# Scores of two units in one step, probabilities in the scores' place, grouped contexts in one bank, and each constant waited for at its first use

## What was changed

The kernel takes up to two units in one score step: both units of a token half of G, and both token halves of S or C. The second unit goes into the other half of each score bank. The exponential is written over the scores that were transposed, so `pT` is gone and `su` has six slots instead of four. Both units of a G context go to one bank and through one reciprocal and one multiply (32 heads). In the prologue each load has its own semaphore, the loads are put in another order, `Wo` is loaded by one transfer and not 32, the value biases are spread and multiplied in two steps of the lists (RB before the first score step, BO before the first transposes), and each engine waits for a constant at its first use. The lists of all five engines have a new order.

```diff
 PE_ORDER = """
-PT1S10' SC0G00' PO1S00' PO1S10' V1C' KP1G' CT1S' V1G' OP1S' SC0G11' ET0 PT0G00' PT0G01' KP1C' SC0G10' LN12'
-PO0G01' QP1C' LN01 PO0G00' SC1C00' KP0S SC1C10' QP0S PT0G10' PT0G11' SC0S10 V0C PT1C00' PO0G10' PT1C10' SC0S00
...
+OP1S' QP0G' V1G' SC0G0' LN01 KP1C' ET0 SC0G1' LN12' KP0S QP1C' QP0S SC1C0' PT0G00' PT0G01' ET1 KP0G PT0G10'
+SC0S0 V0C PO0G0' PT0G11' PT1C00' PO0G1' PT1C10' PO1C00' PO1C10' V0S CT0G' CT1C' KP0C PT0S10 OP1C' PT0S00 PO0S10
...
@@ SyncE's loads ahead of its list @@
+            load(xin, x_v, x_loaded, 0, 0)
+            weight("w_qkv", w_qkv[:], io["w_qkv"])
+            load(xin, x_v, x_loaded, 1, 0)
...
+            weight("w_ao", w_ao[:], io["w_ao"])
             load(ein, e_v, e_loaded, 0, 0)
...
-            for j in range(4):
-                for g in range(8):
-                    lo, at = 64 * (j % 2) + 8 * g, 32 * g + 8 * j
-                    sp.dma_start(g_o[lo:lo + 8, j // 2, :], io["Wo"][at:at + 8, :]).then_inc(s_w1st, 16)
+            weight("w_co", w_co[:], io["w_co"])
+            weight("g_o", g_o[:], io["Wo"])
+            weight("g_q", g_qn, io["Wq"])
             load(mask_c, mc_v, mc_loaded, 0, 0)
+            load(ein, e_v, e_loaded, 1, 0)
+            weight("w_kv", w_kv[:], io["w_kv"])
+            weight("w_q", w_q[:], io["w_q"])
+            load(mask_c, mc_v, mc_loaded, 1, 0)
             for r in range(2):
+                weight("g_k", g_k[:, :, 64 * r:64 * r + 64], io["Wk"])
+            weight("g_v", g_v[:], io["Wv"])
...
+            weight("w_1", w_1[:], io["w_1"])
+            weight("w_2", w_2[:], io["w_2"])
@@ ScalarE @@
-            act.wait_ge(s_small, small)
-            act.wait_ge(s_prep, 3)
...
+            def once(s_what, count):
+                if s_what.name not in seen:
+                    seen.add(s_what.name)
+                    act.wait_ge(s_what, count)
...
                 elif kind == "PT":
-                    half = SLOT[step[2:]] % 2
                     for n in range(2):
                         wait(act, filled, s, step, tile, f"p{n}")
-                        nc.scalar.activation(pT[s][:, half, n * 512:(n + 1) * 512], bank(step, tile, f"p{n}")[:],
-                                             ACT.Exp).then_inc(by_act[s].sem, 1)
+                        nc.scalar.activation(su[s][:, SLOT[step[2:]], n * 512:(n + 1) * 512],
+                                             bank(step, tile, f"p{n}")[:], ACT.Exp).then_inc(by_act[s].sem, 1)
@@ TensorE, the score step @@
                     if n >= 1:
-                        (prior, its) = SCORES[n - 1]
-                        wait(pe, masked, prior[1], prior, its)
+                        (_, rs, ra, rp), its = SCORES[n - 1]
+                        wait(pe, masked, rs, *last_of(masked, rs, [(("SC", rs, ra, t, k), its) for t, k in PAIRS[ra, rp]]))
                     g = JOINT[a]
-                    for c in ((k,) if a == "G" else range(KC)):
-                        lo = 0 if a == "G" else c * g * SEQ
...
+                    for half, (t, k) in enumerate(PAIRS[a, pair]):
+                        for c in ((k,) if a == "G" else range(KC)):
+                            lo = 256 * half + (0 if a == "G" else c * g * SEQ)
...
                     last.then_inc(scored[s].sem, 1)
@@ VectorE, the context step @@
-                    inv = rden[s][:, SLOT[a, t, k], :]
+                    at = SLOT[a, t, 0]
+                    inv = rden[s][:, at:at + heads // 16, :].rearrange("p u h -> p (u h)")
                     link(dve.reciprocal(inv, o[:, :, w - 1]))
```

More of the change, by code:

```diff
@@ L84, in parse, with program @@
     return (word[:letters], *(int(c) if c.isdigit() else c for c in word[letters:])), lag
-def program(order, turns):
+def program(order, turns, **before):
     body = [parse(word) for word in order.split()]
-    return [(step, turn - lag) for turn in range(turns + 1) for step, lag in body if 0 <= turn - lag < turns]
+    steps = [(step, turn - lag) for turn in range(turns + 1) for step, lag in body if 0 <= turn - lag < turns]
+    for kind, once in before.items():
+        at = [step[0] for step, tile in steps].index(kind)
+        steps.insert(at, ((once, 0), 0))
+    return steps
 def jobs_of(step):
@@ L131, in build @@
     turns = io["x"].shape[0] * SEQ // (NSTREAM * TOK)
-    PE, ACTS, DVE, POOL, SP = (program(order, turns) for order in (PE_ORDER, ACT_ORDER, DVE_ORDER, POOL_ORDER, SP_ORDER))
+    PE = program(PE_ORDER, turns, SC="RB", PT="BO")
+    DVE = program(DVE_ORDER, turns, SC="RB", MX="BO")
+    ACTS, POOL, SP = (program(order, turns) for order in (ACT_ORDER, POOL_ORDER, SP_ORDER))
     JOBS = [(step, tile, job, taker) for step, tile in PE for job, taker in jobs_of(step)]
@@ L135, in build @@
     SCORES = [(step, tile) for step, tile in PE if step[0] == "SC"]
+    FIRST = {"DVE SC": DVE.index(next(e for e in DVE if e[0][0] == "RB")),
+             "DVE MX": DVE.index(next(e for e in DVE if e[0][0] == "BO")),
+             "POOL SC": POOL.index(next(e for e in POOL if e[0][0] == "SC"))}
     with ExitStack() as ctx:
@@ L213, in build @@
         res = [sb(f"res{s}", SUB, D) for s in both]
[L214 to L217, removed]
+        su = [sb(f"su{s}", SLOTS, UNIT) for s in both]
+        mx = [sb(f"mx{s}", SLOTS, 16) for s in both]
+        rden = [sb(f"rden{s}", SLOTS, 16) for s in both]
+        g_qn = su[1][:, 4, 0:KC * D].rearrange("p (k n) -> p k n", k=KC)
         scores = psum("scores", 4, 512)
         ring = [psum(f"ring{n}", 512) for n in range(RING)]
[L222 to L225, removed]
+        s_load = {name: sem(f"loaded_{name}") for name in (
+            "w_qkv", "w_ao", "w_q", "w_kv", "w_co", "w_1", "w_2", "g_q", "g_k", "g_v", "g_o", "rows", "mask_s",
+            "cols_1", "cols_S", "cols_2", "cols_C", "cols_3", "cols_M",
+            "rows_S", "rows_C", "rows_M", "rows_G", "gamma_beta")}
         s_const = sem("constants_made")
-        s_turned = sem("biases_turned")
-        s_prep = sem("operands_prepared")
+        s_zeroed = sem("values_zeroed")
+        s_rowed = sem("bias_rows_prepared")
+        s_spread = sem("value_biases_spread")
+        s_offset = sem("self_offset_made")
+        s_ready = {a: sem(f"operands_ready_{a}") for a in "SCMG"}
+        s_biased = sem("bias_rows_ready")
         s_pre = sem("prologue_chain")
@@ L248, in build @@
         by_dve = [Signal(sem(f"bank_emptied_by_dve{s}"),
-                         [(step, tile, "o" if step[0] == "PO" else "out") for step, tile in DVE
-                          if step[0] in ("PO", "OP", "Y") and step[1] == s]) for s in both]
+                         [(step, tile, job) for step, tile in DVE if step[1] == s
+                          for job in ({"PO": ["o"], "OP": ["out"], "Y": ["out"], "RB": ["sc", "g"],
+                                       "BO": ["sc", "g"]}.get(step[0], []))]) for s in both]
         scored = made("scores_filled", PE, "SC")
@@ L298, in load, with weight @@
                 sp.dma_start(tile[s][:], dram[n * NSTREAM + s]).then_inc(signal[s].sem, 16)
-            load(ein, e_v, e_loaded, 0, 0)
-            load(xin, x_v, x_loaded, 0, 0)
-            for tile, name in ((w_qkv, "w_qkv"), (w_ao, "w_ao"), (w_co, "w_co")):
-                sp.dma_start(tile[:], rows(io[name])).then_inc(s_w1st, 16)
-            for j in range(4):
-                for g in range(8):
-                    lo, at = 64 * (j % 2) + 8 * g, 32 * g + 8 * j
-                    sp.dma_start(g_o[lo:lo + 8, j // 2, :], io["Wo"][at:at + 8, :]).then_inc(s_w1st, 16)
+            def weight(name, tile, dram):
+                sp.dma_start(tile, rows(dram)).then_inc(s_load[name], 16)
@@ L315, in _ @@
+            weight("g_v", g_v[:], io["Wv"])
             load(mask_g, mg_v, mg_loaded, 0, 0)
-            load(ein, e_v, e_loaded, 1, 0)
-            load(xin, x_v, x_loaded, 1, 0)
-            load(mask_c, mc_v, mc_loaded, 1, 0)
             load(mask_g, mg_v, mg_loaded, 1, 0)
+            weight("w_1", w_1[:], io["w_1"])
+            weight("w_2", w_2[:], io["w_2"])
+            for name, tile, src in (("rows_M", row_o["M"], io["b2"]), ("gamma_beta", gamma, io["gamma"]),
+                                    ("gamma_beta", beta, io["beta"])):
+                sp.dma_start(tile[:], row_of(src).broadcast_to([P, src.shape[0]])).then_inc(s_load[name], 16)
@@ new lines, in column, with row, spread @@
+            def column(name, tile, src):
+                act.dma_start(tile[:], column_of(src), allow_slow_non_contiguous=True).then_inc(s_load[name], 16)
+            def row(name, tile, src):
+                act.dma_start(tile[0:1, :], row_of(src)).then_inc(s_load[name], 16)
+            def spread(name, tile, src):
+                act.dma_start(tile[:], row_of(src).broadcast_to([P, src.shape[0]])).then_inc(s_load[name], 16)
+            column("cols_S", col_q["S"], io["b_qkv"][0:D])
+            column("cols_S", col_k["S"], io["b_qkv"][D:2 * D])
@@ new lines, in _ @@
```

(162 more changed lines are left out.)

181 lines of the change are left out of this document (74 added, 107 removed).

## What the kernel has to compute

```python
# layer 0
ln_out = layernorm(hidden_states, ln1_s, ln1_b)
q, k, v = split(ln_out @ w_qkv + b_qkv)
x = hidden_states + merge(attention(q, k, v, ltor_mask)) @ w_ao + b_ao
q = layernorm(x, ln2_s, ln2_b) @ w_q + b_q
k, v = split(encoder_states @ w_kv + b_kv)
x = x + merge(attention(q, k, v, cross_mask)) @ w_co + b_co
x = x + gelu(layernorm(x, ln3_s, ln3_b) @ w1 + b1) @ w2 + b2
# attention: scores = scores * mask - 10000.0 * (1.0 - mask); softmax; @ v
# layer 1, per group of 4 query heads on one key head
q = x @ Wq + bq;  k = ctx @ Wk + bk;  v = ctx @ Wv + bv
attn = softmax(q @ k.T * scale + mask)
x = attn @ v @ Wo + bo + x
return (x - mu) * rsqrt(var + EPS) * gamma + beta
```

## Where the time went without the edit

| | before |
|---|---|
| median of three runs | 1087.38 us (1083.89 to 1089.97) |
| the profiled execution | 1084.96 us, its span 1083.2 us |
| granted TensorE clock, mean | 0.962 |
| PE busy | 999.0 us (92%) |
| DVE busy | 769.2 us (71%) |
| ACT busy | 598.6 us (55%) |
| POOL busy | 384.6 us (36%) |
| chain that ended last | PE 71%, ACT 10%, DVE 9%, POOL 3%, DMA 2%, SPq 2%, issue 2% |

### One profiled run, no edit

The page is one execution under the profiler, slowest core; times in us unless marked ns, Lnnn a source line. Parts: engine busy times, 40 slices in busy tenths (PEclk is TensorE's granted clock), DMA queues, the critical chain, the costliest instruction groups (busy, mean ns, idle before and its releaser), DMA issues.

```text
span 1083.2 us, 28693 instructions
## 1 busy us (share of the span) xinstructions
PE 999.0 (92%) x12382; PEld 826.3 (76%) x12382; DVE 769.2 (71%) x1129; ACT 598.6 (55%) x1265; POOL 384.6 (36%) x446
## 2 busy tenths in 40 slices
PE   3568899999999999999999999999999999999775
PEld 2447788788877888788878888787978888787654
DVE  3323786888868786888867886888767886878353
ACT  0324476556566467456566467556566467555231
POOL 0222245224451445224451444224451444224201
PEclk9877999999999999999999999999999999999686
DMA  8200100001000100001000100001000100000000
GB/s 200 62 1 1 43 2 2 16 1 56 2 16 2 42 16 1 16 2 55 2 16 2 54 2 14 4 1 55 3 16 2 55 3 16 2 2 14 1 10 10
DMA packets 30950, 22.27 MB, mean 21 GB/s; under 512 B 14695, under 2 KB 30058, under 8 KB 30826
## 3 DMA queue, kind: packets, MB, share of 16 engines
q1 hardware_dynamic: 26032, 19.60, 5.9%
q10 hardware_dynamic: 4794, 0.84, 0.9%
HBM read 16.24 MB, written 4.19 MB: 19 GB/s over the span
## 4 chain that ended last, share of the span: by engine, by line
PE 71%; ACT 10%; DVE 9%; POOL 3%; DMA 2%; SPq 2%; issue 2%; POOLq 0%; ACTq 0%; DVEq 0%
PE ring L707 19%; PE ring L790 11%; PE ring L777 10%; PE ring L814 8%; PE ring L800 7%; PE scores L766 6%; PE ring L746 6%; PE ring L698 5%; ACT zT L396 2%; ACT z L388 2%; DMA xin<-in_x 1%; DVE su L610 1%; DVE stats L589 1%; DVE su L650 1%; DVE mx L609 1%
## 5 line engine op out<-in xcount | busy, mean ns | idle before, releaser
L429 ACT ACTIVATE pT<-ring 128x512 f32<-128x512 f32 x256 | 137.0, 604 | 102.3 <-PE ring L777 102.1
L610 DVE TENSOR_TENSOR su<-su,mx 128x1024 f32<-128x1024 f32 x128 | 179.8, 1405 | 4.4
L609 DVE TENSOR_REDUCE mx<-su 128x16 f32<-128x1024 f32 x128 | 154.7, 1209 | 2.3 <-POOL su L518 1.5
L777 PE MATMUL ring<-ident,su 128*128 128x128 f32 x1024 | 138.6, 287 | 9.2 <-DVE su L610 9.2
L518 POOL TENSOR_TENSOR su<-su,off_s 128x1024 f32<-128x1024 f32 x32 | 75.6, 2361 | 201.2 <-DVE su L600 201.2
L777 PEld LDWEIGHTS ring<-ident,su 128*128 128x128 f32 x1024 | 120.6, 147 | 29.0 <-issue 12.7
L500 POOL TENSOR_SCALAR negm<-mv 128x2 f32<-128x2 f32 x64 | 12.2, 191 | 328.1 <-DVE mv L592 327.5
L814 PE MATMUL ring<-w,su 128*128 128x256 f32 x512 | 120.8, 385 | 2.8 <-DVE su L650 2.8
L707 PE MATMUL ring<-zT,w 128*128 128x256 f32 x512 | 119.0, 386 | 1.5 <-ACT zT L396 1.5
L518 POOL TENSOR_TENSOR su<-su,off_c 128x1024 f32<-128x1024 f32 x32 | 75.3, 2362 | 103.5 <-DVE su L600 103.4
L707 PEld LDWEIGHTS ring<-zT,w 128*128 128x128 f32 x512 | 96.5, 192 | 16.9 <-issue 2.6
(11 more groups left out here) (155 smaller groups left out, 1869.3 us busy)
## 6 DMA issues: line engine op xcount, KB each, us to landing
ein<-in_ctx SPq DMA_DIRECT2D x16, 256.0 KB, 4.0
xin<-in_x SPq DMA_DIRECT2D x16, 256.0 KB, 4.1
out<-res SPq DMA_DIRECT2D x16, 256.0 KB, 2.2
w<-in_L_xattn_w SPq DMA_DIRECT2D x2, 1024.0 KB, 10.1
mask_c<-in_mask_Bx1xSxS_ff SPq DMA_DIRECT2D x16, 64.0 KB, 2.1
mask_g<-in_mask_Bx1xSxS_ff SPq DMA_DIRECT2D x16, 64.0 KB, 2.3
w_qkv<-in_L_xattn_w_qkv SPq DMA_DIRECT2D x1, 768.0 KB
g_o<-in_L_xattn_Wo SPq DMA_DIRECT2D x32, 8.0 KB
```

What stands on the lines that cost most here:

```text
L429: nc.scalar.activation(pT[s][:, half, n * 512:(n + 1) * 512], bank(step, tile, f"p{n}")[:], ACT.Exp).then_inc(by_act[s].sem, 1)
L609: link(dve.tensor_reduce(top, v, AX.X, ALU.max))
L610: dve.tensor_tensor(v, v, top.unsqueeze(2).to_broadcast([P, 16, SEQ]), ALU.subtract).then_inc(shifted[s].sem, 1)
L777: last = nc.tensor.transpose(b[:, c * P:(c + 1) * P], su[s][:, SLOT[step[2:]], lo:lo + P], ident[:])
```

## Measured

The changed kernel takes 1054.12 us (median of four runs) beside 1085.99 us for the kernel before in the runs timed with it: a ratio of 0.97, with a 95% interval of 0.9676 to 0.9725. One of these four runs, at a mean granted clock of 0.91 where the others have 0.95, took 1075.3 us; it is left out of the ratio and of the differences between medians, for which the changed kernel counts with 1053.4 us, and so is one run of 1951.6 us with the old prologue, far above its other three. The profiled execution is 1053.29 us, its span 1051.5 us against 1083.2 us.

The account below looks back on a forecast made before the run. The prediction took TensorE to set the time in the steady stretch and a common wait for constants to hold the start. It summed 1087.4 - 22 - 5 - 2 + 1 = 1059 us, range 1046 to 1072.

Parts of the forecast that it names:

- the earlier start: Start of the program: first self scores near 23 us instead of 45.17, all behind them moving too, -22 us.
- the steady part: Steady stretch: 5 us from score steps joined in twos and 2 us from closed idle, 7 us in all.
- at most 9.7 us of idle can be closed: Steady stretch: TensorE, busy 690.31 of 700 us, sets the time and keeps every matmul; closed idle gives -2 us.
- A joined pair saves one switch of 0.08 us: TensorE's score steps: joining them in twos saves an estimated 0.08 us, 64 times, -5 us.
- VectorE's fewer reciprocals and multiplies: VectorE: 64 reciprocals and multiplies fewer, off the path, with no time counted for them.
- The tail gives back 1 us: End of the kernel: the larger last context step costs 1 us.
- Exposed masks: Paired score steps: a 1.23 us mask exposed at 40 of 64 pairs adds 49 us, 1108 us; chance of slower 0.03.

## Afterwards

### Why the prediction was right in its time and wrong in its parts

The time was 1054 us where 1059 us with a range of 1046 to 1072 was said. Two large errors cancelled, so that the time fell into the range is luck: the earlier start was to give 22 us and gave 5 to 8, the steady part was to give 7 us and gave 31.7.

**The main cause of the result** is the shorter turn, the time from one tile of a stream to its next: 117.0 us in place of 121.1 us in the steady part. From the first to the last cross scores of stream 0 lie seven turns. The first of them fell by 6.9 us and the other six by 24.8 us, together as much as the span fell (31.7 us); 3.0 us gained ahead of them and 3.0 us lost behind them cancel. With the old prologue put back and the new lists and paired scores kept, the kernel took 1061.0 us, 26 us under the kernel before, with the same turn of 117.0 us.

- *In the steady stretch TensorE is busy 690 of 700 us, so at most 9.7 us of idle can be closed.* From this and the pairs the prediction gave the steady part 7 us; it gave 31.7 us over seven turns. Taking busy time as a limit is the step that failed. The idle that the timeline shows even grew, from 1.1 to 1.5 us per turn; what fell, by 4.6 us per turn, was time in which TensorE counted as busy. The largest known part is the change between matmul forms. One transpose added inside each pair of score units cost 12.8 us more than the same transpose added ahead of the pair, at 13 more changes per turn: 0.12 us per change. The changed kernel has 23 fewer changes per turn (34 against 57), an estimate of 2.8 of the 4.6 us, or 22 us over eight turns. The Trainium skill says in "TensorEngine Tiling (Array Packing)", Key Properties, that changing the tiling mode drains the engine; the 12.8 us agree with that in kind.
- *A joined pair saves one switch of 0.08 us, 64 times: 5 us.* The right mechanism, sized four to five times too small; no run shows the 0.08 us. A score step of one grouped unit holds TensorE 0.62 us and one of two units 1.05 us, so within such a pair the saving is 2 x 0.62 - 1.05 = 0.19 us (for self and cross scores 2 x 0.62 - 1.14 = 0.10 us). The neighbours save too: an MLP step takes 1.92 us between two score steps, 1.82 or 1.83 us with one beside it and 1.73 us among its own kind. With the units of each pair issued one step apart a turn took 123.1 us, 6.2 us more: 2.9 us with no wait shown and 3.3 us of idle, mostly in waits for masks and shifted scores. So the pairs are worth more in these lists than the whole gain over the old ones; that run priced both effects together.
- *The first self scores start near 23 us instead of 45.17, and all behind them moves with them: -22 us.* The first half held (25.1 us), the second failed. With the old prologue back the kernel took 1061.0 us, only 7.6 us more (4.8 us by the spans). VectorE, which works in order, had the cross, MLP and grouped constants and the sums of TensorE's bias matmuls in its queue ahead of the first row maximum. It reached that at 46.03 us, 18 us after its first mask. With only VectorE's queue changed, the constants ahead of the first mask and the bias sums behind the first maximum, the maximum started at 31.67 us and the kernel took 1038.2 us. From the old prologue to that one the whole is 22.8 us by the medians and 19.4 us by the spans. The early start could bring the 22 us; this change did not collect them.
- *VectorE's fewer reciprocals and multiplies are off the path.* Not tested by itself. The grouped contexts hold TensorE 7.9 us per turn in place of 8.3, 0.4 us of the 4.6.
- *The tail gives back 1 us.* It gave back 3.0 us from the last cross scores of stream 0 on, 2.2 of them behind the first grouped scores of stream 1's last tile. The granted clock had a mean of 0.82 there and of 0.86 before, so the larger context step is not shown to be the cause.
- *Exposed masks could make it slower, up to 1108 us.* They did not: from 300 to 900 us no score step waited for a mask. With the units of each pair one step apart such waits came up, and the kernel took 1105.0 us.

What stays open: about 1.4 us of the 4.6 per turn, which are neither the 23 changes at 0.12 us nor the grouped contexts. From start to start, score steps lost 1.1 us of the 4.6, steps of form `128*64` (the grouped contexts among them) 0.5 us and steps of form `128*128` 3.0 us. In both kernels a step of eight `128*128` matmuls takes about 0.1 us more for each neighbour of another form in most of its places; a change with such a step on one side then costs more than the 0.12 us measured around a single transpose. This would account for the rest, but no run shows it, and waits too short to show as idle can also be in it. With the pairs apart a change came to 0.19 us, but that run also had waits. The lists and the paired steps were not separated further.

### What to carry to other kernels

A busy share of 99% on TensorE is no ceiling: measure how long one period of the steady state takes and read from start to start of its steps, in what company each is cheap. Group the matmuls of one tile form, since a change of form cost 0.12 us here, and a period of 121 us had 57 of them. When a common wait at the start is broken up, look at what each in-order queue still has to do ahead of the first tile's chain: the wait can come back there. Here moving VectorE's preparations out of the way gave 14.6 us of span.

### What the runs showed of the hardware

A tiny VectorE instruction can take as long as the GpSimd pass that runs beside it. GpSimd's two offset passes in the changed kernel run from 28.22 to 32.87 us (its timeline, and then VectorE's):

```profile
28.22 4.65 POOL L580 TENSOR_TENSOR su<-su,off_s 128x1024 f32<-128x1024 f32 x2 [14.96 <-DVE su L688]
```

```profile
29.11 1.49 DVE L594 TENSOR_SCALAR bias_q_C<-bias_q_C 128x2 f32<-128x2 f32 x1
30.63 2.25 DVE L595 TENSOR_TENSOR bias_k_masked_C<-bias_k_C,headmask 128x4 f32<-128x4 f32 x1
33.03 0.17 DVE L629 TENSOR_SCALAR bias_cubic<-bias 128x8 f32<-128x8 f32 x1
```

The two instructions on two and four columns took 1.49 and 2.25 us and ended at 30.60 and 32.88 us, the second with GpSimd's second pass. With VectorE's constants prepared ahead of the first mask, no GpSimd pass of that size was under way, and the same two took 0.17 and 0.16 us:

```profile
11.95 0.72 POOL L560 TENSOR_TENSOR rstd<-veps,neghalf 128x2 f32<-128x2 f32 x1
...
12.45 0.17 DVE L593 TENSOR_SCALAR bias_q_C<-bias_q_C 128x2 f32<-128x2 f32 x1 [0.39 <-DMA bias_k_C<-in_L_xattn_b_kv]
...
12.66 0.16 DVE L594 TENSOR_TENSOR bias_k_masked_C<-bias_k_C,headmask 128x4 f32<-128x4 f32 x1
```

The Trainium skill's page "SBUF — State Buffer", Who interferes with whom, says that VectorE and GpSimd share a pair of ports, that whichever instruction issues first keeps it to its end, and that the other one is fully blocked until then. The two long waits agree: each VectorE instruction started after a GpSimd pass and ended with it. The 0.17 us beside the small GpSimd instruction on two columns show no such wait.
